# Indirect transfers spread over more steps, other sets of batches, and a second pair of banks for the last expert tiles

## The diff under test

Four things change. The sets are cut otherwise: the first one is batch 0 alone, then three pairs, then batch 7; three sets of slots and weights are kept instead of two, and the rings of `hrow` and `t1b` grow by one buffer (the staged `w2s` now lies in the weights' ring). The indirect transfers are issued one in four steps inside the attention, one in two or denser later, where they were one in each step. The tiles begin at other steps with other spacing: 15 + 23 + 23 tiles lie in steps 136 to 512, and 23 + 15 behind them, where it was 23 + 23 + 23 and 15 + 15. And from step 524 on every second tile uses two banks of the then unused transpose buffer `tbank`, so up and down products wait for the tile before the last one. ScalarE and VectorE also take what TensorE leaves in the `misc` bank in the order of one table, and VectorE does so ahead of its tile work of the step.

```diff
-SETS = [[0, 1], [2, 3], [4, 5], [6], [7]]
+SETS = [[0], [1, 2], [3, 4], [5, 6], [7]]
...
-TBRING = 4
+TBRING = 5
+HRING = 3
 MIDRING = 3
+SETRING = 3
...
-MOE_FIRST = [STEPS * 1 + 126, STEPS * 3 + 126, STEPS * 5 + 126, 514, 569]
-MOE_EVERY = [5, 5, 3, 2, 1]
-U = [MOE_FIRST[g] + MOE_EVERY[g] * i for g in range(NS) for i in range(TILES[g])]
+MOE_FIRST = [136, 296, 424, 520, 555]
+MOE_EVERY = [8, 5, 4, 1.5, 1]
+SCATTER_EVERY = [4, 4, 4, 2, 0.25]
+GATHER_EVERY = [4, 4, 4, 2, 2, 1, 1, 0.5]
+U = [MOE_FIRST[g] + int(MOE_EVERY[g] * i) for g in range(NS) for i in range(TILES[g])]
...
+FREE_BANKS = min(k for k, at in enumerate(U) if at >= B * STEPS + 12)
...
-GATHER = {b: U[TILE0[g + 1] - 1] + 5 + 8 * i for g, bs in enumerate(SETS) for i, b in enumerate(bs)}
-Z_LAG, ZT_LAG, OUT_LAG, LN2_LAG, POW2_LAG, LN2B_LAG = 10, 12, 14, 14, 15, 17
-END = GATHER[B - 1] + LN2B_LAG + 2
-
-PACE = [1 if SETS[g][-1] < B - 1 else 4 for g in range(NS)]
-SCATTERED_AT = [STEPS * bs[-1] + SCATTER_AT + 2 * NT * len(bs) // PACE[g] + 1 for g, bs in enumerate(SETS)]
+GATHER, free = {}, 0
+for g, bs in enumerate(SETS):
+    for b in bs:
+        GATHER[b] = max(U[TILE0[g + 1] - 1] + 5, free)
+        free = GATHER[b] + int(2 * NT * GATHER_EVERY[b])
+Z_AT = {b: GATHER[b] + int(2 * NT * GATHER_EVERY[b]) + 2 for b in range(B)}
+ZT_LAG, OUT_LAG, LN2_LAG, POW2_LAG, LN2B_LAG = 2, 4, 5, 6, 8
+SCATTERED_AT = [STEPS * bs[-1] + SCATTER_AT + int(2 * NT * len(bs) * SCATTER_EVERY[g]) for g, bs in enumerate(SETS)]
+END = Z_AT[B - 1] + LN2B_LAG + 2
...
+def taken_at(names, lags):
+
+    out, last = {}, 0
+    for at, _, name, i in MISC:
+        if at >= 0 and name in names:
+            last = max(last, at + lags.get(name, 0))
+            out.setdefault(last, []).append((name, i))
+    return out
...
+def transfers_at(step, first, every, count):
+
+    return [i for i in range(count) if first + int(every * i) == step]
...
+        def tile_banks(k):
+
+            if k < FREE_BANKS:
+                return upbank, dnbank, 1
+            back = 2 if k >= FREE_BANKS + 2 else 1
+            return (tbank[:, 0, :], tbank[:, 1, :], back) if k % 2 else (upbank, dnbank, back)
...
                 for m, bs in enumerate(SETS):
-                    d = s - STEPS * bs[-1] - SCATTER_AT
-                    mine = [(t, j) for t in range(NT * len(bs)) for j in range(2)][max(d, 0) * PACE[m]:(d + 1) * PACE[m]]
-                    if d >= 0 and mine:
+                    mine = transfers_at(s, STEPS * bs[-1] + SCATTER_AT, SCATTER_EVERY[m], 2 * NT * len(bs))
+                    if mine:
...
                 for b in range(B):
                     m = SET_OF[b]
-                    d = s - GATHER[b]
-                    mine = [(t, j) for t in range(NT) for j in range(2)]
-                    mine = mine[d:d + 1] if b < B - 1 else mine if d == 0 else []
-                    if d >= 0 and mine:
+                    mine = transfers_at(s, GATHER[b], GATHER_EVERY[b], 2 * NT)
+                    if mine:
...
-                    if s == GATHER[b] + Z_LAG:
+                    if s == Z_AT[b]:
...
             def up(k):
...
-                if k:
-                    pe.wait_ge(s_mid, k)
+                bank, _, back = tile_banks(k)
+                if k >= back:
+                    pe.wait_ge(s_mid, k - back + 1)
+                if k >= FREE_BANKS:
+                    pe.wait_ge(s_mod, CHUNKS * B * H)
                 for c in range(NC):
-                    ins = t.matmul(upbank[:, P * c:P * (c + 1)], wr[:, k % WRING, W_UP + P * c:W_UP + P * (c + 1)],
+                    ins = t.matmul(bank[:, P * c:P * (c + 1)], wr[:, k % WRING, W_UP + P * c:W_UP + P * (c + 1)],
                                    xgT[:, q % 2, P * i:P * (i + 1)], start=True, stop=True)
                 ins.then_inc(s_up, 1)
 
             def down(k):
                 pe.wait_ge(s_mid, k + 1)
-                if k:
-                    pe.wait_ge(s_osl, k)
+                _, bank, back = tile_banks(k)
+                if k >= back:
+                    pe.wait_ge(s_osl, k - back + 1)
```

More of the change, by code:

```diff
@@ L98, in misc_table @@
                      (at + VPROJ, 2, "v", b + 1)]
-        uses += [(GATHER[b] + ZT_LAG, 6, "zT", b), (GATHER[b] + OUT_LAG, 6, "out", b)]
+        uses += [(Z_AT[b] + ZT_LAG, 6, "zT", b), (Z_AT[b] + OUT_LAG, 6, "out", b)]
     for g, bs in enumerate(SETS):
@@ L111 @@
     MISC_AT.setdefault(at, []).append((name, i))
+def taken_at(names, lags):
[5 more added lines that the diff above has]
+    return out
+ACT_TAKES = taken_at(("pv", "yT", "t1T", "h", "hT", "xT", "q", "k", "v", "zT", "xg"), {"pv": 1})
+DVE_NAMES = ("yt", "c2", "proj", "gate", "pos", "out")
+DVE_TAKES = taken_at(DVE_NAMES, {n: 1 for n in DVE_NAMES})
+def transfers_at(step, first, every, count):
+    return [i for i in range(count) if first + int(every * i) == step]
 def mod_place(h):
@@ L154, in build @@
         wo = sb("wo", [P, C])
-        w2s = sb("w2s", [P, PIECES, C])
         vrow = sb("vrow", [PIECES + 3, P])
@@ L220, in build @@
         t1b = sb("t1b", [P, TBRING, NT, C])
-        hrow = sb("hrow", [P, 2, NT, C])
+        hrow = sb("hrow", [P, HRING, NT, C])
         hT = sb("hT", [P, T])
@@ L242, in build @@
         pick = sb("pick", [P, 2, 2 * NT, E])
-        slots = sb("slots", [P, 2, 2, 2 * NT], I32)
+        slots = sb("slots", [P, SETRING, 2, 2 * NT], I32)
         slotf = sb("slotf", [P, 2, 2 * NT])
-        wts = sb("wts", [P, 2, 2, 2 * NT])
+        wts = sb("wts", [P, SETRING, 2, 2 * NT])
         over = sb("over", [P, MOST, E])
         eidf = sb("eidf", [P, MOST])
-        eid = sb("eid", [P, 2, MOST], I32)
+        eid = sb("eid", [P, SETRING, MOST], I32)
         wr = sb("wr", [P, WRING, WROW])
+        w2s = wr[:, :, :].rearrange("p a b -> p (a b)")[:, 0:PIECES * C].rearrange("p (i c) -> p i c", c=C)
         xg = sb("xg", [P, 2, 4, C])
@@ L393, in load_expert @@
                     sp.wait_ge(s_osl, k - WRING + 1)
-                e = sp.value_load(eid[0:1, g % 2, k - TILE0[g]:k - TILE0[g] + 1], min_val=0, max_val=E - 1)
+                e = sp.value_load(eid[0:1, g % SETRING, k - TILE0[g]:k - TILE0[g] + 1], min_val=0, max_val=E - 1)
                 sp.dma_start(wr[:, k % WRING, :], w_dram[bass.ds(e, 1), :, :].rearrange("o p w -> (o p) w"))\
@@ L463, in _ @@
                     g = TILE_SET[k]
-                    ready = STEPS * SETS[g][-1] + SLOTS_AT + 5
+                    ready = STEPS * SETS[g][-1] + SLOTS_AT + 3
                     if s == max(ready, U[k - WRING] + 4 if k >= WRING else 0):
@@ L473, in _ @@
                 for b in range(B):
-                    if s == GATHER[b] + LN2B_LAG + 1:
+                    if s == Z_AT[b] + LN2B_LAG + 1:
                         sp.wait_ge(s_ln2, b + 1)
@@ L589, in _ @@
                                 pool.wait_ge(s_xg[q % 2], 16 * stores_by(q))
-                        for t, j in mine:
+                        for n in mine:
+                            t, j = divmod(n, 2)
                             g.indirect_dma_start(
                                 out=x_dram[m % 2][:, :],
-                                out_offset=bass.IndirectOffsetOnAxis(ap=slots[:, m % 2, j, t:t + 1], axis=0),
-                                in_=hrow[:, bs[t // NT] % 2, t % NT, :], in_offset=None).then_inc(s_scat[m % 2], 16)
+                                out_offset=bass.IndirectOffsetOnAxis(ap=slots[:, m % SETRING, j, t:t + 1], axis=0),
+                                in_=hrow[:, bs[t // NT] % HRING, t % NT, :], in_offset=None).then_inc(s_scat[m % 2], 16)
                 for b in range(B):
                     m = SET_OF[b]
-                    d = s - GATHER[b]
-                    mine = [(t, j) for t in range(NT) for j in range(2)]
-                    mine = mine[d:d + 1] if b < B - 1 else mine if d == 0 else []
-                    if d >= 0 and mine:
+                    mine = transfers_at(s, GATHER[b], GATHER_EVERY[b], 2 * NT)
+                    if mine:
                         qs = [q for q in range(QUAD0[m + 1] - 2, QUAD0[m + 1])]
@@ L609, in _ @@
                                 out=og[:, b % 2, j, t, :], out_offset=None, in_=o_dram[m][:, :],
-                                in_offset=bass.IndirectOffsetOnAxis(ap=slots[:, m % 2, j, tt:tt + 1], axis=0))\
+                                in_offset=bass.IndirectOffsetOnAxis(ap=slots[:, m % SETRING, j, tt:tt + 1], axis=0))\
                                 .then_inc(s_gat[b % 2], 16)
-                    if s == GATHER[b] + Z_LAG:
+                    if s == Z_AT[b]:
                         t0 = NT * SETS[m].index(b)
@@ L616, in _ @@
                             g.tensor_tensor(og[:, b % 2, j, :, :], og[:, b % 2, j, :, :],
-                                            wts[:, m % 2, j, t0:t0 + NT].unsqueeze(2).to_broadcast([P, NT, C]),
+                                            wts[:, m % SETRING, j, t0:t0 + NT].unsqueeze(2).to_broadcast([P, NT, C]),
```

(68 more changed lines are left out.)

## The computation

```python
probs = jax.nn.softmax(att, axis=-1)                       # causal, 16 heads
fire = jax.nn.sigmoid(st * (probs - thr))
mod = probs * (fire + lk * (1.0 - fire))
mod = mod / (jnp.sum(mod, axis=-1, keepdims=True) + 1e-08)
y = jnp.einsum('bhqk,bhkd->bhqd', mod, v)                  # then @ W_proj + b_proj
x = _layernorm(x + y_projected, axis=-1)
h = x @ W_in + b_in
probs = jax.nn.softmax(t @ W_gate + b_gate, axis=-1)       # t: all tokens of h
topv, topi = jax.lax.top_k(probs, TOP_K)                   # weights scaled to sum to 1
mid = jax.nn.relu(jnp.einsum('nd,edh->neh', t, W1) + b1)
eout = jnp.einsum('neh,ehd->ned', mid, W2) + b2
moe_out = jnp.einsum('ne,ned->nd', route, eout)
x = _layernorm(x + moe_out @ W_out + b_out, axis=-1)
```

## The kernel as it stood

| what | value |
|---|---|
| time, median of 3 runs (lowest to highest) | 1084.46 us (1084.3 to 1084.92) |
| profiled execution: its own time | 1090.64 us |
| profiled execution: span | 1088.9 us |
| TensorE matmul busy | 724.0 us, 66% |
| VectorE busy | 683.3 us, 63% |
| ScalarE busy | 620.4 us, 57% |
| GpSimd busy | 600.4 us, 55% |
| granted TensorE clock, mean | 0.875 of full |
| DMA, mean over the span | 107 GB/s |

### One profiled run, no edit

How to read it: one execution, slowest core, us unless ns; L and a number is a source line. 1 busy time by engine, 2 the same in 40 slices (tenths; PEclk the granted TensorE clock), 3 DMA queues, 4 the chain that set the end, 5 groups by cost and what they waited for, 6 DMA issues and landing times.

```text
span 1088.9 us, 18504 instructions
## 1 busy us (share of the span) xinstructions
PE 724.0 (66%) x5687; PEld 567.9 (52%) x5753; DVE 683.3 (63%) x1936; ACT 620.4 (57%) x1584; POOL 600.4 (55%) x814
## 2 busy tenths in 40 slices
PE   2647766676578788875477788783688688732651
PEld 1425554454356566754366666562577677731650
DVE  2745877877568788875268778873477785541221
ACT  3856978976667687765347777674456574100000
POOL 3645656654855465448864565368863473625004
PEclk9979989988889999987689899986789899975895
DMA  2962101103224344324234354323245356732541
GB/s 79 234 171 54 35 25 45 40 25 104 74 83 132 84 137 131 110 71 127 62 89 119 100 148 128 97 84 110 73 132 154 104 184 188 226 122 78 147 157 29
DMA packets 86065, 116.85 MB, mean 107 GB/s; under 512 B 10403, under 2 KB 66126, under 8 KB 85966
## 3 DMA queue, kind: packets, MB, share of 16 engines
q1 hardware_dynamic: 81870, 107.26, 34.0%
q0 software_dynamic: 4096, 8.40, 2.7%
HBM read 92.99 MB, written 26.82 MB: 110 GB/s over the span
## 4 chain that ended last, share of the span: by engine, by line
PE 30%; DVE 18%; issue 17%; POOL 15%; ACT 10%; SPq 5%; DMA 3%; POOLq 0%; ACTq 0%; DVEq 0%; PEldq 0%
PE tbank L1028 5%; ACT ering L735 5%; PE upbank L1069 5%; DVE modt L788 5%; PE dnbank L1078 4%; PE misc L1041 4%; POOL og L608 4%; DVE nmax L967 4%; PE misc L989 4%; ACT tring L682 3%; POOL ering L531 3%; POOL x_scratch L591 3%; PE misc L996 3%; PE sbank L1093 3%; DMA wr<-w_scratch 2%
## 5 line engine op out<-in xcount | busy, mean ns | idle before, releaser
L531 POOL TENSOR_TENSOR ering<-ering,rden 128x512 f32<-128x512 f32 (+3 forms) x512 | 357.6, 723 | 319.7 <-DVE rden L776 318.1
L682 ACT ACTIVATE tring<-tbank,hb,hs 128x512 f32<-128x512 f32 (+1 forms) x384 | 266.5, 711 | 125.2 <-PE tbank L1028 121.8
L967 DVE TENSOR_REDUCE nmax<-sbank 128x1 f32<-128x512 f32 (+3 forms) x512 | 237.3, 484 | 126.8 <-PE sbank L1095 124.7
L735 ACT ACTIVATE ering<-sbank,nmax 128x512 f32<-128x512 f32 (+3 forms) x512 | 268.7, 529 | 83.0 <-DVE nmax L967 77.3
L788 DVE SCALAR_TENSOR_TENSOR modt<-tring,ha,tbank 128x512 f32<-128x512 f32 (+1 forms) x384 | 249.4, 649 | 50.8 <-ACT tring L682 49.8
L1028 PE MATMUL tbank<-ident,ering 128*128 128x128 f32 x1280 | 219.8, 298 | 47.9 <-POOL ering L531 47.9
L1093 PE MATMUL sbank<-kstack,qstack 128*128 128x256 bf16 (+3 forms) x446 | 129.5, 321 | 126.9 <-ACT ering L735 99.9
L1028 PEld LDWEIGHTS tbank<-ident,ering 128*128 128x128 f32 x1280 | 158.2, 155 | 70.9 <-POOL ering L531 51.8
L1093 PEld LDWEIGHTS sbank<-kstack,qstack 128*128 128x128 bf16 x512 | 54.2, 106 | 186.5 <-ACT ering L735 127.3
L1069 PE MATMUL upbank<-xgT,wr 128*128 128x128 f32 x792 | 115.2, 292 | 25.5 <-DMA wr<-w_scratch 15.1
L1078 PE MATMUL dnbank<-wr,mid 128*128 128x128 f32 x792 | 114.4, 291 | 16.4 <-DVE mid L915 13.5
(11 more groups left out here) (146 smaller groups left out, 744.0 us busy)
## 6 DMA issues: line engine op xcount, KB each, us to landing
wr<-w_scratch SPq DMA_DIRECT2D x99, 578.0 KB, 3.8
qstack<-q_scratch SPq DMA_DIRECT2D x192, 32.0 KB
xg<-x_scratch SPq DMA_DIRECT2D x21, 256.0 KB, 3.2
o_scratch<-osl SPq DMA_DIRECT2D x21, 256.0 KB, 4.5
q_scratch<-qpart SPq DMA_DIRECT2D x24, 128.0 KB, 2.7
k_scratch<-kpart SPq DMA_DIRECT2D x24, 128.0 KB, 2.3
kstack<-k_scratch SPq DMA_DIRECT2D x32, 96.0 KB
x_scratch<-osb SPq DMA_DIRECT2D x2, 1472.0 KB, 11.2
```

Of the source, the lines that this page charges most:

```text
L531: g.tensor_tensor(e, e, rden[:, h % ERING, i:i + 1].to_broadcast([P, w]), ALU.mult).then_inc(s_prob, 1)
L682: a.activation(tring[:, n % TRING, 0:w], tbank[:, c, 0:w], ACT.Tanh, bias=hb[:, h % H:h % H + 1], scale=hs[:, h % H:h % H + 1]).then_inc(s ...
L735: a.activation(ering[:, h % ERING, P_OFF[q]:P_OFF[q] + w], sbank[:, (CHUNKS * h + Q_BANK[i]) % 2, Q_COL[i]:Q_COL[i] + w], ACT.Exp, bias=nm ...
L967: v.tensor_reduce(nmax[:, h % ERING, i:i + 1], sbank[:, (CHUNKS * h + Q_BANK[i]) % 2, Q_COL[i]:Q_COL[i] + w], AX.X, ALU.max, negate=True). ...
```

## Forecast, written ahead of the run

A chain over all engines, with GpSimd's product once per step, was taken to bound the attention. 830 + 6 + 122 + 10 + 35 = 1003 us of span, 4 us less as a timed run: 1000 us, range 968 to 1042.

## Measured

New time over old: 0.9337, so faster.

The changed kernel takes 1013.65 us (median of 4 runs, 1011.6 to 1014.69) against 1084.69 us for the kernel before in the same comparison: a ratio of 0.9337, 95% interval 0.9315 to 0.9359, so 71 us less. The profiled execution has a span of 1011.8 us. That of the kernel before was 6 us slower than its median (1090.64 us), so a difference taken against its trace can be some 6 us too large.

The account below looks back on a forecast made before the run.

Parts of the forecast that it names:

- The spreading absorbs them: Inside the attention, one indirect transfer in four steps adds 0.3 us per step, which fits into GpSimd's idle time.
- The attention's end: The attention was to end near 830 us instead of 910, 80 us gained, helped by 61 instead of 69 tiles inside.
- the slow stretches: Parts of the attention with one scatter or gather per step, taking 2.3 to 2.4 us per step.
- the quiet ones: Parts of the attention with tiles running and few indirect transfers, taking 1.5 to 1.6 us per step.
- The hole in the tail: Behind the attention, 48 us brought only two tiles, since batch 7's scatters stood in GpSimd's queue with gathers.
- The tail's terms: After the attention: 6 us, 38 tiles about 122 us, about 10 us waiting for batch 7's scatters, 35 us to finish.
- The second pair of banks: In the tail, weight loads rather than banks set the 3.4 us per running tile, so a second pair adds little.
- From span to time: For the whole kernel, a timed run was put 4 us below the span of 1003 us, giving 1000 us.

## Review

### Why the prediction was right in its size, and where its steps missed

The forecast was 1000 us, 968 to 1042, and faster with a chance of 0.93; the kernel takes 1013.65 us. It said that GpSimd's indirect transfers, one in each step, make steps of 2.3 to 2.4 us, that at one in four steps they fit into GpSimd's idle time, and that the tail gains nothing on balance.

**The main cause.** The attention is 75 us shorter (its last step begins at 835.0 instead of 909.8 us), chiefly because GpSimd is no longer full where it issues indirect transfers. Each one holds GpSimd's in-order queue for 1.0 us, ahead of the products that TensorE waits for. Putting the transfers back to one per step, with all else as changed, gave back 42 of the 71 us (1055.46 us). That it is GpSimd's time and not the moved rows is shown by a pair of runs: the kernel before without 80 of the transfers in its attention ended it 58.1 us earlier, and with an idle addition of 1.04 us on GpSimd in place of each, moving nothing, 49.2 of these were back (by the times 47.3 of 51.7 us). The Trainium skill, "DMA: Bandwidth & Descriptors", section "SWDGE vs HWDGE vs iDMA", says that for DMAs issued from GpSimd, indirect ones too, one of its own cores computes the descriptors in software; this case's trace agrees, with 998 ns of GpSimd busy for one scatter of 128 rows.

**The spreading absorbs them: right, but for a small cost.** The forecast put a transfer in every fourth step at no cost. With 64 of them taken out of the changed kernel the attention ended 8.8 us earlier (11 us by the ratios of the times), 0.14 to 0.17 us each, against 0.88 us each for the same 64 at one per step. Steps 181 to 292 with 24 of them took 181.7 us; the kernel before, with none there, took 180.3, and 24 at one per step made it 198.7 us.

**The attention's end: the sum right, its split wrong, and the sum in part by luck.** Forecast 830 us, measured 835.0. The forecast gave the slow stretches the rate of the quiet ones (1.5 to 1.6 us per step), 35 and 33 us less for what stood in 475 to 575 and 700 to 800 us; measured over the same steps it is 35.2 us (97.9 to 62.7) and 30.3 us (100.0 to 69.7). But it took their whole excess as the cost of transfers. With the transfers left out of the kernel before, these same steps became only 22.7 and 19.6 us shorter (75.2 and 80.4 us), so 12.5 and 10.7 us of this had another source. The 80 us were put down to the spreading, with eight fewer tiles as a help that got no number. Measured, the spacing is 47.5 us of the attention (882.5 - 835.0), and 27.3 us (909.8 - 882.5; up to 6 less, as the trace of the kernel before is of a slow execution) come from the rest of the change. The rest is real without any transfers as well: with the transfers left out of both kernels, the changed one ends its attention 25.5 us earlier (826.2 against 851.7 us). The order on VectorE can hold up to 9 of these, by the run that put VectorE's tile work first again (3.5 us by the middle values, which can't be told from nothing). The others would be the new places of sets and tiles, eight tiles fewer in the attention and the new lags; these were not tried apart, and the split stays open. So an error in one term (spreading, too large) was made good by terms that had no number.

**The hole in the tail: its length right, its cause named in part.** The forecast said that 48 us with two tiles were lost because batch 7's scatters stood in GpSimd's queue with gathers. In the trace of the kernel before they do stand together (eight scatters mixed with eight gathers of batch 6, 972.7 to 992.9 us), but the first 12 us are something else. What waited in 960 to 1008 us:

```profile
PE misc L989 <- POOL z L622: 28.4, 1, 28.4
POOL og L608 <- DMA o_scratch<-osl: 12.4, 1, 12.4
```

Batch 7's routing places were ready only at 972 us, 62 us after the attention, so there was nothing to scatter sooner, and GpSimd stood for 12.4 us until the stores of batch 6's tiles had landed. Only then came the queue of which the forecast spoke. Until 998 us TensorE stood, 28.4 us in all, at the transposes of batch 6's sum, which GpSimd made after the gathers and scatters, and the next tile started at 1004.7 us. In the changed kernel the places come at 899 us, 64 us after the attention. That latency is unchanged; 23 tiles now stand over it instead of 15, and the first tile of batch 7 follows 6.1 us behind the one before it (913.7 to 919.8 us), some 3 us more than the usual step. That covered latency is the likely reason why eight more tiles cost the tail nothing; no run puts it to the test by itself.

**The tail's terms.** Between the attention's end and the tiles the forecast's sum had 6 us; it is 13 (835 to 848), with the first tile's up product inside it. The chain of waits of the changed kernel shows what it is:

```profile
835.78 1.01 POOL x_scratch L630
836.79 0.30 issue
837.10 3.74 DMA x_scratch<-hrow,slots
840.84 0.02 issue
840.86 0.02 SPq L421
840.87 0.03 issue
840.90 2.85 DMA xg<-x_scratch
843.75 0.04 issue
843.79 1.11 PE misc L1020 x4
```

The spread scatters of batches 5 and 6 run up to the set's first tile, and scatter, landing, load and transposes follow one another: a price of the wider spacing. The other tiles were put at 122 us plus 10 of waiting and took 130. The end was put at 35 us and is 34. Together with the attention's 5 us this makes 1012 us of span instead of 1003 (5 + 7 - 2 - 1 = 9).

**The second pair of banks: right.** It was said to add little, as the tiles run at the pace of their weights' loads. Without it the kernel took 1020.03 us, some 6 us more, with intervals that just touch. With it the tiles take 3.5 us each with 189 to 225 GB/s moving, where those of the last set took 3.4 us at 169 GB/s before.

**From span to time: wrong by 6 us, and this made the miss larger.** The forecast took 4 us off the span, because the profiled execution of the kernel before had a span of 1088.9 us and the median time was 1084.46. But that execution's own time was 1090.64 us: it was an execution 6 us slower than the median, and a time is 1.7 to 1.8 us more than its span (1013.53 against 1011.8 us). So the 14 us between 1000 and 1013.65 us are 5 of the attention, 7 of the wait before the tiles, 3 gained behind it, and 6 of this term (-4 instead of +2), less 1 for rounding.

### What to carry to other kernels

Look for the engine that is full in a stretch even if it is half idle over the span: here GpSimd had 55% of the span and 84 to 87% of the stretches that were slow. An indirect transfer of 128 rows was 1.0 us of work in GpSimd's queue here, so issue it at a spacing at which the queue keeps its idle time, and cut the sets of work so that there is room for that spacing. To see whether a transfer costs by what it moves or by what it holds, put an operation of the same length in its place. And look at where the moved work went: a stretch that has lost its transfers proves nothing about the spacing, the one that has received them does.

When a latency can't be shortened (here 62 to 64 us from the attention's end to the last batch's places), count how much ready work stands over it; and never let an engine's in-order queue meet a late result ahead of work that is ready. Convert a span to a time by the profiled execution's own time, not by the median.

### What the runs showed of the hardware

- The granted clock follows the waiting. TensorE was granted 0.74 and 0.76 of 2.4 GHz (between its levels of 1.2 and 2.4 GHz) in the two stretches in which it stood behind GpSimd, and 1.00 and 0.95 over the same steps once it did not. With the idle additions on GpSimd and no transfer at all it was 0.74 and 0.80.
- A scatter of 128 rows of 512 bytes, the last one ahead of the tail in the changed kernel, took 3.74 us from its start to its landing, and 0.96 of these held GpSimd. In the kernel before the page's median from issue to landing is 2.3 us over its scatters.
- The same transfer costs by how densely it is issued: 0.88 us of attention each at one per step, 0.14 us each at one in four steps, at 1.0 us of GpSimd's time in both cases.
